# Another interleaving of four streams on every engine, and filler matmuls in one place instead of ten

### Which function is being tuned?

```python
x = x + 0.5 * moe(norm(x))        # "MOE":  3-layer router (128-512-512-8), top 2 of 8 experts, 40 slots each
x = x + window_attn(norm(x))      # "WINDOW": 16 query heads, 4 key heads of size 8, window +-128
x = x + 0.5 * moe(norm(x))        # "MOE", same weights
x = x + 0.5 * gated(norm(x))      # "GATED": silu(x @ Wg) * (x @ Wu) @ Wd, 128-384-128
x = x + resonance_attn(norm(x))   # "RESONANCE": 16 heads, sigmoid instead of softmax
x = x + 0.5 * gated(norm(x))      # "GATED", same weights

# router of moe
h = relu(x @ rW1 + rb1); h = relu(h @ rW2 + rb2); scales = softmax(h @ rW3 + rb3)
```

### Which lines change?

All four strings of `ORDER` are replaced by other interleavings of the same steps; no step is added or dropped. `EXTRA` shrinks from 10 places with 15 matmuls in all to one place with 7, ahead of `router2` of stream 0 in the first block. `AT_START` stays 11.

```diff
--- before.py
+++ after.py
@@ -95,25 +95,23 @@
 
 
 ORDER = {
-    "tensor": ("0010030301332332301031112103212212232102555655755855955030221001031000120021003032110311010101100212"
-               "0210033101031331133131232322213012012332201322323322310231030321023020301112320333132123122322032125"
-               "5565575585595510210231101030121323321011031131111100100012001023303330033030232332232012223222021203"
+    "tensor": ("0030300313130121321103102210322312022312555555555560280213070910321000120100311032113011021013313003"
+               "5121001330133123230022210231120323102232013232301221032312003120312031311320123303210323223120232126"
+               "5555555555719010821251301030121323301101112131031100101021003233031030330330213223223022230222120203"
                "123232"),
-    "scalar": ("5400441300003133332203111112222233110022554655755855555039201001122133203000001010010111111331302213"
-               "3202322323322310100322311000311233233132222200331122556557558555591203110012132311010311311100111100"
-               "020033020333000332323333222012222222013232"),
-    "gpsimd": ("013b2aad01320123a02bbcc13cdd0000000001111111113302332232232133322232a1302012310a2bbbd1db3c011a3d0203"
-               "a31d2cc203c2"),
-    "vector": ("0004100144331200333201133243223003111022113211302222401555524365575584559500002222011113300010033200"
-               "0311111111222330333333222221000011110031133002330223320011122233300111132232332221022555565573558559"
-               "5110012120102110313003213231033121111111113020300000000002131133333333332200222222222200101333302122"
-               "321023232"),
+    "scalar": ("0404340031330111230321041123222231035210255555556082310705901212133523001500110010113300103112323120"
+               "2323232310220321003120103311331210233235022223102312655555557519085211030121323101011113100311051012"
+               "033001230303033020323132322222022321023232"),
+    "gpsimd": ("031203b12c01bda32aad0213ccbd000100110011301131032232323021233322132210302ab1ab231012b3d101c3d02a03db"
+               "3accc212d032"),
+    "vector": ("0040330443120310013342121031132140022101233233122102241055255345555555680020027209111330001103223001"
+               "1031101121133332333322222201000011103102010332312031131232230033101032302223312212216552535555555579"
+               "1108101021210101230302313231031310132210111031100230103103000212331310303213323020322022332023212022"
+               "023123232"),
 }
 
 AT_START = 11
-EXTRA = {("router1", 0, 0): 3, ("norm_t", 1, 0): 2, ("prefix", 1, 0): 1, ("prefix", 2, 0): 1, ("prefix", 3, 1): 1,
-         ("dispatch", 1, 1): 1,
-         ("resonance", 1, 2): 2, ("resonance", 1, 4): 1, ("resonance", 1, 5): 1, ("stack1_t", 0, 0): 2}
+EXTRA = {("router2", 0, 0): 7}
 
 ON_TENSOR = {"norm_t", "router1", "router2", "logits", "logits_sum", "prefix", "dispatch", "experts", "share_t", "slots",
              "combine", "qkv", "stack_t", "row_max", "context_t", "heads_t", "project", "gate_up", "down", "norm_t2",
```

### Where does the old version spend its time?

One profiled execution on the slowest core, in us unless ns is written; L12 is line 12 of the kernel. 1 busy time (PEld: TensorE's weight loads), 2 busy tenths in 40 slices (PEclk: granted clock), 3 DMA queues, 4 the chain that ended last, 5 costly groups with the idle time before them and its releaser, 6 DMA issues.

```text
span 328.7 us, 6737 instructions; the slowest of 8 cores (327.1 to 328.7 us)
## 1 busy us (share of the span) xinstructions
PE 301.2 (92%) x2474; PEld 237.5 (72%) x2474; DVE 208.4 (63%) x625; ACT 176.3 (54%) x384; POOL 100.0 (30%) x245
## 2 busy tenths in 40 slices
PE   7599997997899999999999997998899899999985
PEld 5499986996766454554599986998777746665785
DVE  3766666642797767783477565434899936735685
ACT  3545423543547676559945423443343597798631
POOL 4030214401420224316501024210554467471100
PEclk9779999999999999999999999999999999999998
DMA  7994000000000000000000000000000000000010
GB/s 121 319 280 170 3 1 2 0 2 1 0 2 0 2 0 3 0 2 2 0 3 2 0 2 0 2 1 1 2 0 3 1 2 2 0 3 2 0 34 33
DMA packets 2048, 8.24 MB, mean 25 GB/s; under 512 B 224, under 2 KB 992, under 8 KB 1760
## 3 DMA queue, kind: packets, MB, share of 16 engines
q1 hardware_dynamic: 2016, 7.81, 8.3%
HBM read 7.28 MB, written 0.52 MB: 24 GB/s over the span
## 4 chain that ended last, share of the span: by engine, by line
PE 68%; DVE 12%; ACT 8%; issue 7%; DMA 2%; POOL 1%; SPq 0%; POOLq 0%; DVEq 0%; ACTq 0%
PE psum L569 7%; PE psum L570 6%; PE psum L572 6%; PE psum L671 5%; PE psum L682 5%; PE psum L940 4%; PE psum L754 4%; PE psum L557 4%; PE psum L808 4%; PE psum L549 3%; PE psum L923 3%; DVE big_r L1629 3%; PE psum L792 3%; PE psum L709 2%; DMA x<-x_dram 2%
## 5 line engine op out<-in xcount | busy, mean ns | idle before, releaser
L1629 DVE TENSOR_REDUCE big_r<-psum 128x4 fp32r<-128x1024 f32 x32 | 38.0, 1222 | 10.2 <-PE psum L761 10.1
L569 PE MATMUL psum<-big_r,rW_halves 128*128 128x256 f32 x128 | 38.3, 299 | 1.6 <-issue 1.6
L1256 POOL TENSOR_TENSOR rstd<-var_eps,minus_half 128x2 f32<-128x2 f32 (+1 forms) x24 | 18.2, 760 | 67.6 <-DVE var_eps L1407 67.6
L570 PE MATMUL psum<-big_r,rW_halves 128*128 128x256 f32 x128 | 36.8, 288 | 0.0
L572 PE MATMUL psum<-big_r,rW_halves 128*128 128x256 f32 x128 | 36.7, 287 | 0.0
L1117 ACT ACTIVATE hid<-psum 128x1024 f32<-128x1024 f32 x24 | 24.9, 1037 | 5.7 <-PE psum L792 3.8
L569 PEld LDWEIGHTS psum<-big_r,rW_halves 128*128 128x128 f32 x128 | 25.1, 196 | 2.6 <-issue 2.6
L570 PEld LDWEIGHTS psum<-big_r,rW_halves 128*128 128x128 f32 x128 | 25.2, 197 | 0.0
L572 PEld LDWEIGHTS psum<-big_r,rW_halves 128*128 128x128 f32 x128 | 25.1, 196 | 0.0
L754 PE MATMUL psum<-kT_r,qT_r 128*128 128x512 f32 x64 | 22.9, 440 | 1.1 <-ACT kT_r L1179 0.4
L1426 DVE TENSOR_SCALAR xn<-x,mean_var,rstd 128x128 f32<-128x128 f32 x48 | 16.1, 394 | 12.2 <-POOL rstd L1256 12.2
(11 more groups left out here) (214 smaller groups left out, 779.3 us busy)
## 6 DMA issues: line engine op xcount, KB each, us to landing
w_expert<-w_expert_dram SPq DMA_DIRECT2D x2, 2048.0 KB, 20.6
kT<-w_router_dram SPq DMA_DIRECT2D x2, 512.0 KB, 10.1
qT<-w_quantised_dram SPq DMA_DIRECT2D x1, 576.0 KB, 23.1
w_dense<-w_dense_dram SPq DMA_DIRECT2D x1, 544.0 KB, 22.9
out_dram<-x SPq DMA_DIRECT2D x4, 128.0 KB, 1.8
x<-x_dram SPq DMA_DIRECT2D x1, 384.0 KB, 6.8
kT<-w_router_dram SPq DMA_DIRECT2D x1, 256.0 KB, 3.0
x<-x_dram SPq DMA_DIRECT2D x1, 128.0 KB, 2.1
```

The source lines that it names most:

```text
L569: pe.matmul(o, weights[0], high, start=start, stop=False)
L570: pe.matmul(o, weights[1], high, start=False, stop=False)
L1256: pool.tensor_tensor(rstd[s][:, 0:rows, :], var_eps[s][:, 0:rows, :], minus_half[:, 0:rows, :], ALU.pow) \
L1629: dve.tensor_reduce(qs[s][:, t, 4 * m:4 * m + 4, USED:USED + 1], cols("row_max", s, n, 0, 0, 2 * PSF).rearrange("p (g k) -> p g k", g=KV), ...
```

### How fast was the old version?

| what | before |
|---|---|
| time, median of 3 runs (range) | 330.79 us (330.37 to 330.98) |
| span of the profiled execution, slowest core | 328.7 us (cores 327.1 to 328.7) |
| PE busy | 301.2 us (92%) |
| PEld / DVE / ACT / POOL busy | 237.5 / 208.4 / 176.3 / 100.0 us |
| chain that ended last | PE 68%, DVE 12%, ACT 8%, issue 7%, DMA 2%, POOL 1% |
| granted TensorE clock in 40 slices, tenths | 9, 7, 7, then 9 (90% or more) to the end but for one 8 |

### What was predicted before the run?

The prediction took TensorE to bound the kernel, busy 301 of 328.7 us. Its terms summed as 330.8 - 0.5 - 1.3 + 0 = 329.0 us, range 324.5 to 333.5.

### Did it help?

The kernel now needs 2.3% less time.

| | before | after |
|---|---|---|
| time, median of 4 runs (range) | 330.88 us (330.37 to 331.45) | 323.05 us (322.75 to 324.01) |
| ratio, 95% interval | | 0.9768 (0.9752 to 0.9783) |
| span of the profiled execution, slowest core | 328.7 us | 321.4 us (cores 317.4 to 321.4) |

A forecast was written before the change was run, and what follows sets the result against it.

The forecast's parts named there:

- -0.5 for the clock at the start: Ahead of the router's second layer, seven constants' matmuls fill the wait and save part of the 2.3 us half-clock cost: -0.5 us.
- -1.3 for the constants' matmuls that go: Ten constants' matmuls ahead of prefix, dispatch, stacking and resonance go: at most 3.6 us, taken as -1.3 since many fill waits.
- 0 for the new interleaving: Across the kernel, the same work with other waits moves both ways: taken as 0, about 3 us either side.
- strongest way to a slower kernel: A joining step waits again for its last stream, adding a gap like the 3.8 us idle from 75 to 90: about 333 us.
- the 3.0 that the prediction gave them at half clock: Ahead of the router's second layer, the seven constants' matmuls take 3.0 us at half clock and delay that layer by 1.5.

### Why was the prediction wrong: the new order was priced at nothing?

The prediction was 329.0 us (324.5 to 333.5), as -0.5 for the clock at the start, -1.3 for the constants' matmuls that go, and 0 for the new interleaving, "no row prices it". Measured: 323.05 us, from 330.88.

**The main cause is the order, and in it the place of the shares' transposes.** The order is the sequence in which TensorE and the other engines take up the steps of the four streams. With the new order and the old constants' matmuls the kernel took 324.65 us, 5.9 us less than before; with the old order and the new constants it never came below 330.41. With the new kernel, but the four transposes of the shares per block (a share is the weight with which an expert's result goes to a token) put back among the experts, the whole gain was gone: 331.20 us. The traces show how. While the experts run, TensorE hardly waits (20.13 busy of 20.7 us before), so the 24 matmuls of the transposes lengthen that stage: 20.7 and 19.9 us with them in the two blocks, 17.3 without them at full clock. The stretches behind, in which slots, combine, norm and QKV follow one another with waits for ScalarE and VectorE, stayed at 14.4 and 20.2 us with the transposes in them (in the second block three of the four; one stream's stands ahead of the experts), as they were at 14.2 and 20.3 without. They fill waits there.

**The step that failed: the new interleaving priced at 0, with 3 us either side.** It measured -5.9 us. The trace of before could price its largest part. The diff turns `555655755855955` (5 the experts, 6 to 9 the shares' transposes) into a run of 5s with 6 to 9 behind them; the chain of before has a group of these transposes at 0.66 us,

```profile
65.36 0.66 PE psum L654 x6
```

and the stretch from 75 to 90 us, which the prediction used, had only 11.24 busy of 15 us. Eight such groups, four per block, are 5.3 us. The prediction took that stretch as its strongest way to a slower kernel and did not ask which work the new order put into it.

**It was not certain from these rows, though.** The same move by a rough rule, within the old order, made the kernel slower, 335.05 us: the experts fell to 17.4 us, but the combine waited 4.2 us for VectorE's copy of a transposed share, and the stretch behind grew from 14.2 to 18.9 us. With the places paired as in the new order, in the first block alone, that stretch stayed at 14.3 us, the experts fell to 18.8, and the kernel was 0.9 us faster. So a moved step pays where every engine that takes part has its half of it in time.

**The two terms for the constants, -0.5 for the start and -1.3 for the ten that go, meet the measured 1.8 us in sum, partly by luck.** That is the difference of the new kernel to the one with the new order and the old constants (ratios 0.9822 and 0.9768). It is made of three parts, and the prediction had two of them. The start brought more than 0.5: the seven matmuls ran within a wait, the clock from 15 to 20 us was 1.00 on all cores instead of 0.50 to 0.75, and the experts began 1.5 us earlier on average. (They took 2.87 us, near the 3.0 that the prediction gave them at half clock, but did not delay the router's second layer, since in the new order the transposes ahead of them ran at 10.98 instead of 12.56.) Without its six constants' matmuls the resonance attention took 65.8 us instead of 67.4, more than the whole 1.3 for those removed; in the old order the same six were worth only 0.2 (66.5 and 66.3).

The third part the prediction put at nothing: without the constants ahead of the first block's prefix sums the clock fell there on some cores. From 45 to 60 us the granted clock of the new kernel's slowest core averaged 0.77, between the two levels of 2.4 and 1.2 GHz, where before it was 1.00. That core's first experts took 19.8 us, and those of a core that kept the full clock 17.3. Over all traced kernels, one execution of each, 13 of 24 cores show such a fall without these constants and 1 of 40 with them; the kernels with them also have the old constants at the start, so that those ahead of the prefix sums hold the clock is likely, not isolated. The page "TensorE: Matmul & The Clock Gate" of the Trainium skill, in its part 1, says that "the default state is throttled, and activity releases the throttle". The trace agrees in part: on the slowest core the clock fell between two waits of TensorE (1.5 us for the chosen experts, a wait of 0.5 in the kernel before, and 0.9 for the dispatched tokens), and was back at 1.00 from 60 us on, within the busy stage of the experts. But another core had the same two waits, 1.5 and 0.9 us, and kept 1.00 throughout.

**A smaller part whose step no run isolated:** the first attention took 71.0 instead of 72.8 us. That figure appears in each traced kernel with the new order there (71.0 with the old constants, 70.9 with the transposes moved back) and not with the old (72.6 with only the first block's steps moved). Which of its steps does it stays open. The kernel with the transposes moved back lost 8 us, where its stages account for 6.1 and the profiled execution for 6.3; the rest is in executions without a trace, whose longest cores had the lowest mean clocks (330.8 us at 0.964).

**How far the start and the rest are apart:** with the old order and constants up to the first experts, and the new order from there, the kernel took 325.39 us, 2.5 us above the new one by the ratios. That is not the start alone: seven of its cores were as fast as those of the new kernel (319.7 to 320.5 us against 317.4 to 321.4), and the eighth, with 323.8 us, had the clock at 0.66 from 265 to 275 us.

### What carries over to other kernels?

With static orders, look for a stage where the busiest engine never waits and ask which work in it nobody needs yet; look for waits right behind it, and move that work there, 2.6 us per block here. Then follow the moved step on every engine it touches: where VectorE's copy of it came late, the combine waited 4.2 us, and the same move made the kernel 4.5 us slower. When the time is that of the slowest core, look at every core before calling an effect one of the order: the dent of the clock near 50 us looked like one on the slowest cores alone, and the other cores showed that it goes with the constants' matmuls. The busy share of TensorE moves little with such gains, 92% before and 93% after for 2.3% of the time. The Trainium skill, in "Perfetto Trace Analysis", section "Identifying the Most-Contended Engine", says that matmul busy share is not a good measure of how close a kernel is to its limit. No run here measures that distance; the two shares are at least no argument against it.

### What was unexpected of the hardware?

Whether the clock falls in one place differs from core to core of one execution, with the same program. In the new kernel six of eight cores fell below 1.00 from 45 to 60 us, though a seventh with the same two waits of TensorE there (1.5 and 0.9 us) stayed at 1.00. With single constants' matmuls ahead of the prefix sums only 1 of 40 cores fell.

A busy TensorE does not by itself have its full clock. The old order with the new constants took 330.41 us once and about 343 three times. In a traced one of the three, TensorE's clock was 0.50 from 275 to 290 us on the slowest core, though it was busy for all 15.00 us: 91 matmuls of the attention, against 164 in the same stretch of before. Two more cores had such a fall, and the five without it took 326.4 to 328.9 us, as in before. What set it off is open; the missing constants' matmuls are one candidate. A kernel that had them, with only the steps around the first experts changed, also took 338.21 us in one of its ten executions, with one core at a mean clock of 0.954.
